# Latent attention: the causal mask accumulated by TensorE, in place of VectorE's additions

### What is the reference?

```python
latent_kv = x @ w_kv_down
k, v = split(latent_kv @ w_kv_up)
q = x @ w_q
att = einsum('bqhd,bkhd->bhqk', q, k) * 64 ** -0.5
att = where(causal, att, -inf)
y = einsum('bhqk,bkhd->bqhd', softmax(att), v)
return y @ w_out
```

### Which lines change?

VectorE's additions and their semaphore go. After the scores of a turn's two units, TensorE multiplies the bf16 identity with the bf16 mask rows into the diagonal columns of each bank (one matmul for each unit, accumulating), and that matmul signals that the bank is filled. The maximum waits for this signal.

```diff
-        masked = Count(sem("masked"), units, [], units)
...
-                def masked_(name, back):
-                    t, hs = unit(name)
-                    to_act.wait_filled(dve, "s" + name, back)
-                    last = to_act.bank("s" + name, back)[:, :].rearrange("p (h j) -> p h j", h=len(hs))[:, :, P * t:]
-                    nc.vector.tensor_tensor(last, last, c["mask_rows"][:, 0:len(hs), :], ALU.add)\
-                        .then_inc(masked.sem, 1)
-
                 def maximum(name, back):
                     hs = unit(name)[1]
-                    dve.wait_ge(masked.sem, masked.done(name, back))
+                    to_act.wait_filled(dve, "s" + name, back)
...
-                        for name in twins(i) if back else []:
-                            masked_(name, back)
...
-                            ins = nc.tensor.matmul(to_act.bank("s" + name, back)[:, width * s:width * s + width],
+                            nc.tensor.matmul(to_act.bank("s" + name, back)[:, width * s:width * s + width],
                                              qT[u][rows, h // 2, P * t:P * t + P],
-                                             kT[u][rows, h // 2, 0:width], start=s == 0, stop=s == heads - 1)
-                            if s == heads - 1:
-                                ins.then_inc(to_act.filled.sem, 1)
+                                             kT[u][rows, h // 2, 0:width], start=s == 0, stop=False)
+                    for name in names:
+                        diagonal = to_act.bank("s" + name, back)[:, :].rearrange("p (h j) -> p h j", h=heads)
+                        nc.tensor.matmul(diagonal[:, :, P * t:], c["ident_bf"][:, :], c["mask_rows"][:, 0:heads, :],
+                                         start=False, stop=True).then_inc(to_act.filled.sem, 1)
```

### What does the profiler show before the change?

The page is one execution under the profiler, slowest core; times in us unless marked ns, Lnnn a source line. Parts: engine busy times, 40 slices in busy tenths (PEclk is TensorE's granted clock), DMA queues, the critical chain, the costliest instruction groups (busy, mean ns, idle before and its releaser), DMA issues. The chain is left out here.

```text
span 593.8 us, 12054 instructions; the slowest of 8 cores (584.7 to 593.8 us)
## 1 busy us (share of the span) xinstructions
PE 488.2 (82%) x4557; PEld 402.9 (68%) x4557; DVE 389.0 (66%) x954; ACT 360.9 (61%) x853; POOL 293.6 (49%) x312
## 2 busy tenths in 40 slices
PE   1699798875569997776799877788889999899995
PEld 1356566654358886664588766677668787779995
DVE  2076768874777865456887754637677677866764
ACT  1379989882576875354878754266676757553342
POOL 2265978764877750156787601344455534432110
PEclk9998989997798988797989989989898999999999
DMA  6400000002410010000000100040000000000000
GB/s 167 153 2 2 3 1 3 2 1 66 117 27 11 20 33 4 2 2 18 18 2 19 33 5 1 11 133 2 0 3 2 1 2 1 1 2 2 10 11 19
DMA packets 14188, 13.50 MB, mean 23 GB/s; under 512 B 4018, under 2 KB 11954, under 8 KB 14002
## 3 DMA queue, kind: packets, MB, share of 16 engines
q1 hardware_dynamic: 14130, 12.72, 8.1%
HBM read 9.02 MB, written 0.52 MB: 16 GB/s over the span
## 5 line engine op out<-in xcount | busy, mean ns | idle before, releaser
L2110 ACT ACTIVATE l_probs<-l_act,l_neg_max 128x256 f32<-128x256 f32 (+1 forms) x128 | 52.0, 426 | 40.8 <-DVE l_neg_max L2037 40.7
L685 POOL TENSOR_TENSOR t_probs<-t_probs,t_neg_max 128x512 f32<-128x512 f32 x48 | 48.8, 1039 | 32.7 <-DVE t_neg_max L760 32.7
L2003 POOL TENSOR_TENSOR l_probs<-l_probs,l_sums 128x512 f32<-128x512 f32 x48 | 49.1, 1041 | 30.3 <-DVE l_sums L2061 30.3
L750 DVE SCALAR_TENSOR_TENSOR t_probs<-t_tanh_qk,token_pack_sb,t_dve 128x512 f32<-128x512 f32 x48 | 33.5, 740 | 39.9 <-ACT t_tanh_qk L866 39.8
L2500 ACT ACTIVATE e_hT<-l_act 128x512 f32<-128x512 f32 x32 | 19.1, 597 | 32.8 <-PE l_act L176 32.8
L923 PE MATMUL t_act<-t_qk,t_q_kept 32*128 32x256 f32 (+1 forms) x256 | 29.9, 363 | 8.4 <-DVE t_probs L750 7.8
L1176 POOL TENSOR_TENSOR w_invQ<-w_lengthsQ,minus_half 128x16 f32<-128x16 f32 x8 | 30.3, 3782 | 8.7 <-DVE w_lengthsQ L1261 8.5
L866 ACT ACTIVATE t_tanh_qk<-t_act,t_inv_beta 128x512 f32<-128x512 f32 x48 | 30.8, 705 | 6.0 <-PE t_act L923 5.9
L2181 PE MATMUL l_act<-l_kT,l_qT 64*128 64x128 f32 (+1 forms) x256 | 27.5, 343 | 6.9 <-ACT l_probs L2110 6.8
L2031 DVE TENSOR_TENSOR l_act<-l_act,mask_rows 128x256 f32<-128x256 f32 (+1 forms) x48 | 22.2, 509 | 15.5 <-PE l_act L2181 15.4
L2046 DVE COPY l_pT<-l_dve 128x512 f32<-128x512 f32 x48 | 30.8, 680 | 1.0 <-PE l_dve L2192 0.9
(11 more groups left out here) (321 smaller groups left out, 1613.3 us busy)
## 6 DMA issues: line engine op xcount, KB each, us to landing
w_v_mid<-w_v SPq DMA_DIRECT2D x16, 130.0 KB, 2.3
wqkv_sb<-L_ffn_wqkv SPq DMA_DIRECT2D x2, 768.0 KB, 8.8
kv_up_sb<-L_attn_w_kv_up SPq DMA_DIRECT2D x1, 1024.0 KB, 8.0
e_sb<-L_ffn_w SPq DMA_DIRECT2D x1, 1024.0 KB, 6.4
e_sb<-L_ffn_w SPq DMA_DIRECT2D x8, 128.0 KB, 4.9
w_sb<-L_ffn_w SPq DMA_DIRECT2D x2, 341.0 KB, 8.5
token_pack_sb<-token_pack SPq DMA_DIRECT2D x1, 560.5 KB, 6.2
x_sb<-x SPq DMA_DIRECT2D x2, 256.0 KB, 5.9
```

The lines of the kernel that those rows point to most:

```text
L685: nc.gpsimd.tensor_tensor(p, p, neg_max[:, j, 0:len(gs)].unsqueeze(2) .broadcast_to((P, len(gs), P * (t + 1))), ALU.add).then_inc(shifted. ...
L750: nc.vector.scalar_tensor_tensor(probs[:, j % SLOTS, :], tanh_qk[:, j % TANHS, :], alpha, to_dve.bank("bil" + name, back)[:, :], ALU.mult, ...
L2003: nc.gpsimd.tensor_tensor(p, p, sums[:, at, 0:len(hs)].unsqueeze(2) .broadcast_to((P, len(hs), P * (t + 1))), ALU.mult).then_inc(divided.s ...
L2110: ins = nc.scalar.activation(probs[:, at % SLOTS, s * width:(s + 1) * width], bank[:, s * width:(s + 1) * width], ACT.Exp, bias=neg_max[:, ...
```

### What were the times without the change?

| | before |
|---|---|
| time, median of 3 runs | 595.16 us (593.71 to 595.16) |
| profiled execution, its own time | 595.75 us |
| its span (slowest core) | 593.8 us |
| spans of the 8 cores | 584.7 to 593.8 us |
| busy: PE / DVE / ACT / POOL | 488.2 / 389.0 / 360.9 / 293.6 us |
| mask additions (L2031, VectorE) | 48, 22.2 us, starting from 396.2 to 520.1 us |
| row maxima (L2037, VectorE) | 48, 30.6 us |
| score matmuls (L2181, TensorE) | 256 records, 27.5 us |

### What did the forecast say?

In the latent attention TensorE (middle) and the chain through VectorE (near the end) were taken to set the pace in turns. -14.0 + 8.0 = -6.0 us, with about 1 us taken back, gave 590.0 us, range 584.5 to 596.5.

### What happened to the run time?

Faster: a run takes 1.0% less time than it did.

The changed kernel takes 587.82 us (median of 4 runs, 587.52 to 588.36) against 594.43 us of the kernel before in all its runs (median of 4, 591.90 to 595.16). The ratio is 0.9897, 95% interval 0.9865 to 0.9930: 6.1 us less, interval 4.2 to 8.0.

The account below looks back on a forecast made before the run.

Parts of the forecast that it names:

- The step that took the additions off the chain at 14.0 us: Latent attention, 395 to 530 us: VectorE's mask additions hold 10.4% of the chain of waits; removing them gives -14.0 us.
- The 1 us that was taken back: Latent attention: some shortened stretches run into TensorE's own work, which becomes the limit; about 1 us less gain.
- The step that gave an addition's 1.28 us for about 0.5 us or less: Turns with the addition on the chain: 1.28 us becomes about 0.5 or less; first unit's maximum can start after first matmul.
- The step that priced the matmuls at 8.0 us: 48 mask matmuls in TensorE's stream: 16 turns at 0.23 us plus 8 at 0.54 us, at most +8.0 us.
- The way to end slower: TensorE limits nearly everywhere, the additions only tie with it, the matmuls remain: about 600 us; slower by over 0.3%: 0.15.

### Why was the prediction right, and which terms of it were not?

The prediction summed -14.0 us (VectorE's additions off the chain of waits) and +8.0 us (the matmuls in TensorE's stream), took 1 us back and came to 590 us. The kernel came to 587.82 us, 6.1 us less by the ratio (interval 4.2 to 8.0). Direction and mechanism held. That the sum of the two terms, -6.0 us, held as well is luck: each was too large by about 4 us, and the errors cancel.

**The main cause** of the gain is that VectorE's additions stood between the scores and the maxima, where ScalarE and through it TensorE waited for them. Taking them away was worth 9.8 us (6.7 to 13.0) without any mask matmuls (a kernel with no mask took 0.9834 of the time before) and 10.1 us with them (a kernel that masks on both engines took 1.0067, the changed one 0.9897). It is their place and not VectorE's load: with 27.9 us of additions put back at the end of the turns the kernel took 587.25 us, as the changed one, and the stage (from the first scores to the experts) 122.0 us against 120.5.

**The step that took the additions off the chain at 14.0 us** was mis-sized: 9.8 to 10.1 us. The 14.0 us were their share of the chain of waits, and a chain says what was waited for last, not what comes next. With the addition gone TensorE's own stream is next, and close behind. In the third sequence the first turn, with an addition of 1.28 us on the chain, takes 4.82 us before and 4.19 us with no mask at all: 0.6 us gained, since TensorE's other work fills the rest. The room was about TensorE's idle time: 4.9, 2.7, 0.8 and 3.1 us in the four sequences before, 11.6 us together, read on a core that lost no time to the clock. The kernel with no mask gained 4.0, 2.4, 1.1 and 3.0 us there, 10.6 us together (126.9 to 116.3). The 1 us that was taken back for this should have been about 4 us.

**The step that gave an addition's 1.28 us for about 0.5 us or less**, where the addition is on the chain, held where TensorE had gaps: in the first turn of the stage 0.34 us of matmul stands ahead of the maximum, and the turn went from 4.76 to 3.90 us.

**The step that priced the matmuls at 8.0 us** was mis-sized as well: 3.7 us (changed kernel against no mask; 4.2 us by the stage) to 4.0 us (both against before). It was an upper bound, and said so, with every turn counted. Where TensorE sets the pace, a pair of 256 columns lengthened the turn by 0.21 us (5.12 to 5.33), about the 0.23 us of the prediction, and a pair of 512 by 0.40 us (6.39 to 6.79), where the prediction had 0.54. At those prices all 24 turns would cost 16 x 0.21 + 8 x 0.40 = 6.6 us, an estimate; the rest, down to about 4 us, is what fell into TensorE's gaps.

**The way to end slower** (TensorE is the limit nearly everywhere, only the matmuls remain) is what happened in the turns without a gap, such as those that went from 5.12 to 5.33 us. The third sequence as a whole lost 0.5 us by them (32.2 to 32.7), though its two first-rows turns still got shorter (4.82 to 4.60 and 6.90 to 6.79 us). The first, second and last sequences won 3.9, 1.3 and 1.7 us.

**Not foreseen** was the clock. Before, TensorE ran at the lower of its two levels for 3.4 to 6.8 us of this stage on every core; after, on none. It goes with the additions' place: in the one profiled execution of each kernel, all eight cores of the kernel that masks on both engines fell to the lower level too (3.4 us on seven, 6.8 us on one), and none did with no mask or with the additions at the end of the turns. So the 9.8 and 10.1 us hold the clock's share. Its price can be read from the cores of the kernel before, which differ in when it happened: nothing in the fourth and fifth turns (13.39 us for both together with it and without it), 1.1 us in the tenth (8.0 against 6.87), 1.6 us in the sixth (7.17 against 5.56). The stage took 126.9 us on the two cores that lost nothing to it, so the mask itself gave 6.3 us there (to 120.6), and the clock 1.1 to 2.8 us more on the other six. What reaches the time is less certain, as the slowest core is chosen by the stages ahead too: the stage begins between 386 and 396 us on the cores of either kernel.

### What carries over to other kernels?

Work on a second engine between a producer and its consumer cost its full length here only while the producer, TensorE, had gaps. So do not take the chain's share (14.0 us here) as the gain, but set the producer's idle time in each stretch beside it (11.6 us here, of which 10.6 were won without the matmuls). Moving such work into the producer's stream paid where TensorE had gaps, and cost where it was full, so weigh the two by stretches, not by an average. An added matmul is priced by what the whole turn grows by, with the instruction behind it included: 0.21 and 0.40 us for a pair here, not the 0.32 and 0.54 us of its own pieces on the chain.

### What did the runs show of the hardware?

On the chain, eight transposes of full height took 1.02 us directly behind the scores, which use half of the array's rows, and 0.87 us behind the mask matmuls, which use all of them. TensorE's timeline, where an instruction counts up to the start of the next, gives the same transposes 1.03 us in the kernel with no mask (first two lines) and 0.96 us in the changed kernel (last two):

```profile
469.27 1.09 PE L2182 MATMUL l_dve<-ident_sb,l_probs 128*128 128x128 f32 x8
470.30 1.53 PE L2203 MATMUL l_act<-l_pT,l_v 128*64 128x128 f32 x24
...
460.04 1.04 PE L2184 MATMUL l_dve<-ident_sb,l_probs 128*128 128x128 f32 x8
461.00 1.53 PE L2205 MATMUL l_act<-l_pT,l_v 128*64 128x128 f32 x24
```

So a small part of what a mask pair takes, 0.07 to 0.15 us by the view, is a cost that the next instruction paid before. The Trainium skill, "TensorEngine Tiling (Array Packing)", section Key Properties, says that a change of the tiling mode drains TensorE. The 0.07 to 0.15 us would fit that, but no run here tells it apart from other differences between scores and mask matmuls (type, weights).

The clock fell right behind a stretch in which TensorE had been waiting; with the change TensorE hardly waits there, and the clock stayed. Ten microseconds of core 0, before and after:

```profile
432.00:442.00 10.00, 8.03 (x64) 7.75 (x62) 6.71 (x13) 7.28 (x30) 3.83 (x4) 0.83 0.01 2
```

```profile
432.00:442.00 10.00, 9.92 (x95) 8.99 (x95) 6.77 (x18) 7.61 (x31) 6.12 (x7) 1.00 0.00 1
```

A granted share of 0.83 of 2.4 GHz over 10 us is 3.4 us at 1.2 GHz. Not every such wait brought a fall. Here is the fall on core 0 of the kernel before, and the same place in its program on core 1, where TensorE waited about as long and the clock stayed:

```profile
432.80:434.80 2.00, 0.64 (x11) 0.67 (x13) 1.97 (x5) 1.80 (x8) 0.00 (x0) 1.00 0.00 0
434.80:436.80 2.00, 2.00 (x18) 1.88 (x15) 1.64 (x4) 2.00 (x6) 0.00 (x0) 0.63 0.04 8
...
437.00:439.00 2.00, 0.48 (x8) 0.52 (x10) 2.00 (x5) 1.65 (x7) 0.00 (x0) 1.00 0.00 0
439.00:441.00 2.00, 2.00 (x25) 1.88 (x23) 1.61 (x6) 2.00 (x6) 0.00 (x0) 1.00 0.03 8
```

A low clock is not dear by itself: the same 3.4 us cost nothing, 1.1 or 1.6 us, by what set the pace in the turn that it fell on. In the fourth and fifth turns of the first sequence the two together took 13.39 us with it and without it, so something other than TensorE's speed set their pace.
